# Three kinds of tile split into float16 pairs in SBUF and turned by DMA, in a decoder layer on one core

**Profile.** How to read it: one execution, slowest core, us unless ns; L and a number is a source line. 1 busy time by engine, 2 the same in 40 slices (tenths; PEclk the granted TensorE clock), 3 DMA queues, 4 the chain that set the end, 5 groups by cost and what they waited for, 6 DMA issues and landing times.

```text
span 641.8 us, 14312 instructions
## 1 busy us (share of the span) xinstructions
PE 610.5 (95%) x5356; PEld 414.8 (65%) x5356; DVE 522.9 (81%) x1376; ACT 417.3 (65%) x789; POOL 339.7 (53%) x472
## 2 busy tenths in 40 slices
...
DMA packets 31461, 45.63 MB, mean 71 GB/s; under 512 B 5664, under 2 KB 22560, under 8 KB 29856
## 3 DMA queue, kind: packets, MB, share of 16 engines
q1 hardware_dynamic: 30848, 44.20, 22.0%
...
## 4 chain that ended last, share of the span: by engine, by line
PE 58%; DVE 14%; SPq 9%; ACT 7%; DMA 4%; POOL 4%; issue 3%; POOLq 0%; ACTq 0%; DVEq 0%
PE ps_b L672 20%; PE ps_b L840 13%; PE ps_b L855 12%; SPq L634 8%; PE ps_b L746 4%; PE ps_b L767 3%; DVE ps_b L1118 3%; PE ps_b L776 2%; DMA st<-qk 2%; PE ps_b L729 2%; DVE qk L1100 1%; DMA hp<-in_sgT_dram 1%; ACT ps_b L950 1%; PE ps_b L725 1%; ACT ph L949 1%
## 5 line engine op out<-in xcount | busy, mean ns | idle before, releaser
L1320 POOL TENSOR_TENSOR ph<-p,ph 128x512 f16<-128x512 f32 x96 | 110.1, 1161 | 42.2 <-ACT ph L873 41.9
L1118 DVE CUSTOM_DVE_ANT_0 ps_b<-ps_b,future 128x256 f32<-128x256 f32 (+3 forms) x256 | 118.6, 518 | 14.4 <-PE ps_b L729 10.2
L840 PE MATMUL ps_b<-xqT,sg 128*128 128x256 f16 x1024 | 124.6, 272 | 0.1
L855 PE MATMUL ps_b<-sd,hp 128*128 128x512 fp8e4 x512 | 119.4, 379 | 0.0
L1316 POOL TENSOR_TENSOR hp<-gt,hp 128x512 f16<-128x512 f32 x64 | 73.7, 1159 | 86.3 <-ACT hp L873 86.0
L840 PEld LDWEIGHTS ps_b<-xqT,sg 128*128 128x128 fp8e4 x1024 | 98.2, 98 | 17.1 <-DVE gt L1231 0.7
L672 PE MATMUL ps_b<-xhl,wh 128*128 128x256 f16 x480 | 83.0, 273 | 0.8 <-DVE tops L1118 0.5
L855 PEld LDWEIGHTS ps_b<-sd,hp 128*128 128x128 f16 x512 | 49.0, 98 | 50.0 <-POOL hp L1316 0.7
L1277 POOL TENSOR_SCALAR_AFFINE_SELECT p<-p 128x256 f32<-128x256 f32 (+1 forms) x96 | 45.9, 490 | 49.9 <-ACT p L936 49.3
L936 ACT ACTIVATE p<-ps_b 128x512 f32<-128x512 f32 x96 | 54.7, 603 | 22.4 <-PE ps_b L746 21.8
L672 PE MATMUL ps_b<-xhl,wl 128*128 128x256 f16 x240 | 65.4, 272 | 0.0
...
## 6 DMA issues: line engine op xcount, KB each, us to landing
st<-qk SPq DMA_DIRECT2D x192, 64.0 KB, 2.0
...
```

The source lines that it names most:

```text
L840: ins = pe.matmul(ps[:, a * HALF:(a + 1) * HALF], sg[:, ("gg", "uu").index(name), c, ht * P:(ht + 1) * P], xqT[:, c, :], start=c == 0, sto ...
L855: ins = pe.matmul(ps[:, :], hp[:, (UNITS * s + n) % HP_SLOTS, h, a, t * P:(t + 1) * P], sd[:, ht, :], start=ht == h == 0, stop=ht == HT - ...
L1118: ins = dve.tensor_tensor_reduce(scores, scores, future[:, S - width:S], 1.0, -3e38, ALU.add, ALU.max, tops[:, g // 2, j:j + 1, g % 2, qt ...
L1320: pool.tensor_tensor(out_, in_, hi, ALU.subtract).then_inc(signal, 1)
```

**Timings so far.**

| What | Value |
|---|---|
| Time, median of 3 (lowest to highest) | 644.89 us (644.58 to 645.95) |
| The profiled execution: its time, its span | 643.53 us, 641.8 us |
| PE (TensorE matmuls) busy | 610.5 us, 95% |
| DVE (VectorE) busy | 522.9 us, 81% |
| ACT (ScalarE) busy | 417.3 us, 65% |
| POOL (GpSimd) busy | 339.7 us, 53% |
| Mean granted TensorE clock | 0.984 of full speed |
| DMA: bytes, mean rate | 45.63 MB, 71 GB/s |

**Task.**

```
x  = layernorm(x + attention(x))                 # 16 heads of 32, causal, float32, X is 4 x 512 x 512
E  = softmax((c Wq' + bq)(c Wk' + bk)')          # c = ctx, 4 x 512 x 256; E is 512 x 512 for each batch
x  = layernorm(x + x E')
xq = round(127 / max|r| * r) clipped, r = rms_norm(x)     # then divided by its scale
x  = layernorm(x + (silu(xq sign(Wg)') * (xq sign(Wu)')) sign(Wd)')
```

**Modification.** The 48 transposes of 128 x 512 tiles (16 of heads, 16 of rows, 16 of energies) are no longer made by TensorE. ScalarE rounds the float32 tile in SBUF to its high half, GpSimd subtracts to get the low half, and SyncE issues one DMA transpose that turns both halves (eight 128 x 128 blocks of float16) into the operand buffer. VectorE's 48 subtractions out of PSUM are gone, and so are the 48 uses of PSUM banks. Three SBUF buffers are new, 4 KB a partition each, and the scratch space of dynamic DMA is set to 4096. All six lists of steps are written anew; they are left out here.

```diff
+        ohl = sb("ohl", [P, 2, 2, S], F16)
+        rhl = sb("rhl", [P, 2, 2, S], F16)
+        ehl = sb("ehl", [P, 2, 2, S], F16)
...
+            def turn(dst, t, src, signal):
+                sp.dma_start_transpose(dst[:, :, :, t * P:(t + 1) * P].rearrange("p h c m -> p (h c) m"),
+                                       src.rearrange("p h n -> p (h n)")).then_inc(signal.sem, 16)
+
+            def turn_heads(s, t):
+                wait(sp, to_lo, s, t + 1)
+                wait(sp, o1_sum, s, 0)
+                wait(sp, e_exp, s // 2, T)
+                turn(oT, t, ohl[:, t, :, :], to_in[t])
+
+            def turn_rows(s, t):
+                wait(sp, tx_lo, s, t + 1)
+                wait(sp, x2_sum, s, 0)
+                wait(sp, cq_lo, s // 2, 2)
+                turn(x1T, t, rhl[:, t, :, :], tx_in[t])
+
+            def turn_energies(b, t):
+                wait(sp, ta_lo, b, t + 1)
+                wait(sp, x2_sum, 2 * b, 0)
+                turn(aT, t, ehl[:, t % 2, :, :], ta_in[t % 2])
...
-            def flip_energies(b, t):
-                wait(pe, e_norm, b, t + 1)
-                flip(("ta", b, t), e32[:, t % 2, :].rearrange("p (c q) -> p c q", c=C))
-
-            def flip_heads(s, t):
-                wait(pe, o_out, s, NG)
-                flip(("to", s, t), o[:, s % 2, :, t, :])
-
-            def flip_rows(s, t):
-                wait(pe, o1_sum, s, t + 1)
-                flip(("tx", s, t), rows[:, 2 * (s % 2) + t, :].rearrange("p (c q) -> p c q", c=C))
...
             def project_out(s, t):
                 wait_for(pe, w_lo, 13)
-                wait(pe, to_lo, s, t + 1)
+                wait(pe, to_in[t], s, 16)
...
             def cross(s, t):
-                wait(pe, ta_lo, s // 2, T)
-                wait(pe, tx_lo, s, t + 1)
+                for arrived in ta_in:
+                    wait(pe, arrived, s // 2, T // 2 * 16)
+                wait(pe, tx_in[t], s, 16)
...
             def flip_heads(s, t):
-                wait(act, o1_sum, s, 0)
-                wait(act, e_exp, s // 2, T)
-                flipped(("to", s, t), oT, to_hi)
+                wait(act, o_out, s, NG)
+                wait(act, to_in[t], s, 0)
+                split(ohl[:, t, 0, :].rearrange("p (g d) -> p g d", g=NG), o[:, s % 2, :, t, :], to_hi.sem)
...
-                "ta": lambda b, t: flipped(("ta", b, t), aT, ta_hi, ta_lo),
-                "to": lambda s, t: flipped(("to", s, t), oT, to_hi, to_lo),
-                "tx": lambda s, t: flipped(("tx", s, t), x1T, tx_hi, tx_lo),
...
+            def heads_low(s, t):
+                wait(pool, to_hi, s, t + 1)
+                low(ohl[:, t, 1, :].rearrange("p (g d) -> p g d", g=NG), o[:, s % 2, :, t, :],
+                    ohl[:, t, 0, :].rearrange("p (g d) -> p g d", g=NG), to_lo.sem)
```

More of the change, by code:

```diff
@@ L106 @@
[L106 to L110, removed]
+lw0.0 lw0.1 lw0.3 lw0.2 lw1.0 lw1.1 lw1.2 lw1.3 lc0 bi sm lx1 lw2.2 lw2.0 lw2.1 lw2.3 lw3 lg0 lg1 lr1 lr0 sk0.0.0.0
@@ new lines @@
+tx1.0.0 tx1.0.1 sh1.1.1 sk2.0.0.0 sk2.0.0.3 zn0.1.0 sk2.0.0.1 zn0.1.1 sk2.0.0.2 lr3 sk2.0.1.1 sk2.0.1.2 sk2.0.1.3
+sk2.0.1.0 to1.1.0 to1.1.1 sh2.0.0 lx6 tx1.1.0 tx1.1.1 sk2.1.0.0 sk2.1.0.1 sk2.1.0.3 sk2.1.0.2 sk2.1.1.3 sk2.1.1.0
+sk2.1.1.2 sk2.1.1.1 sh2.0.1 ta2.0 sh2.1.0 ta2.1 ta2.2 zn1.0.0 zn1.0.1 lr4 ta2.3 to2.0.0 lc3 to2.0.1 lx7 tx2.0.0
+tx2.0.1 sh2.1.1 sk3.0.0.2 sk3.0.0.1 sk3.0.0.3 sk3.0.0.0 zn1.1.0 zn1.1.1 lr5 to2.1.0 to2.1.1 sh3.0.0 sk3.0.1.1
+sk3.0.1.2 sk3.0.1.3 tx2.1.0 sk3.0.1.0 tx2.1.1 sk3.1.0.1 sk3.1.0.2 sk3.1.0.0 sk3.1.0.3 sh3.0.1 zn2.0.0 ta3.0 ta3.1
@@ new lines @@
+mx0.1.0.5@4 mx0.1.0.7@7 mx0.1.0.2@2 mx0.1.1.5@6 mx0.1.0.4@2 st0.0.1.1@1 mx0.1.1.3@2 mx0.1.1.1@4 mx0.1.1.4@1
+mx0.1.1.2@0 mx0.1.1.6@3 qk1.0.0@7 st0.0.2.0@2 st0.0.2.1@0 st0.0.3.1@1 st0.0.2.2@4 mx0.1.1.7@6 pv0.0.0.0@5 pv0.0.0.1@5
+pv0.0.0.2@5 st0.0.3.0@3 pv0.0.0.3@5 nm0.1.0@6 st0.0.3.2@2 pv0.0.1.0@0 qk1.0.1@7 mx0.1.2.7@6 mx0.1.2.0@5 mx0.1.3.1@3
+mx0.1.2.1@4 pv0.0.1.1@0 mx0.1.2.4@1 pv0.0.1.2@0 pv0.0.1.3@0 mx0.1.2.2@5 mx0.1.3.2@4 mx0.1.2.3@2 st0.1.0.0@7
+pv0.0.2.0@5 pv0.0.2.1@5 pv0.0.2.2@5 pv0.0.2.3@5 st0.1.0.3@0 st0.1.0.1@2 mx0.1.2.5@1 mx0.1.3.3@7 st0.1.1.1@2
@@ new lines @@
+mx0.1.3.0@1 mx0.1.2.6@5 st0.1.0.2@5 st0.1.0.4@6 st0.1.1.0@1 st0.1.0.5@3 mx0.1.3.4@4 st0.1.0.6@6 st0.1.1.4@1
+st0.1.1.6@2 pv0.0.3.0@5 st0.1.1.2@4 mx0.1.3.7@7 pv0.0.3.1@5 pv0.0.3.2@5 mx0.1.3.5@1 mx0.1.3.6@0 pv0.0.3.3@5
+pv0.1.0.0@1 pv0.1.0.1@1 qk1.0.2@0 nm0.1.1@6 en0.3@5 pv0.1.0.2@1 pv0.1.0.3@1 st0.1.1.3@4 st0.1.1.5@3 qk1.0.3@6
+pv0.1.1.0@4 pv0.1.1.1@4 st0.1.3.2@5 st0.1.2.0@3 st0.1.2.2@0 st0.1.2.5@7 pv0.1.1.2@4 pv0.1.1.3@4 st0.1.2.3@3
+st0.1.3.4@6 op0.0.0@2 st0.1.2.1@1 st0.1.3.1@0 st0.1.2.6@4 mx1.0.0.1@3 st0.1.2.4@1 st0.1.3.6@7 va1.0.1@2 mx1.0.0.0@4
@@ new lines @@
+st0.1.3.3@1 pv0.1.2.0@5 pv0.1.2.1@5 st0.1.3.0@4 pv0.1.2.2@5 pv0.1.2.3@5 va1.0.0@3 st0.1.3.5@6 mx1.0.1.2@0 mx1.0.0.2@4
+op0.0.1@5 mx1.0.1.1@4 pv0.1.3.0@1 pv0.1.3.1@1 mx1.0.1.0@6 pv0.1.3.2@1 pv0.1.3.3@1 xm0.0.0@4 nm1.0.0@1 mx1.0.2.0@0
+mx1.0.3.0@6 xm0.0.1@4 op0.1.0@1 op0.1.1@4 tq0.0.0@1 qk1.1.1@2 tq0.0.1@4 ib0@1 mx1.0.2.2@0 mx1.0.3.2@3 mx1.0.3.1@7
+mx1.0.2.1@5 gg0.0.1@4 gg0.0.2@1 gg0.0.3@5 uu0.0.0@0 gg0.0.0@6 qk1.1.0@7 nm1.0.1@6 xm0.1.0@3 uu0.0.1@7 xm0.1.1@6
+mx1.1.0.1@7 mx1.1.0.0@3 uu0.0.3@2 st1.0.0.0@6 uu0.0.4@1 st1.0.0.1@0 qk1.1.2@4 mx1.1.0.3@5 mx1.1.0.2@7 cp1.0@0 cp1.1@6
@@ new lines @@
+mx1.1.2.1@0 pv1.0.2.1@6 pv1.0.2.2@6 pv1.0.2.3@6 dn0.0.0.3@4 mx1.1.2.5@3 mx1.1.2.4@6 st1.0.3.1@0 st1.0.3.0@5 ib1@2
+dn0.0.1.3@1 mx1.1.3.1@0 st1.0.3.2@2 mx1.1.2.7@6 tq0.1.1@5 en1.3@3 mx1.1.2.6@1 va1.1.0@2 gg0.1.0@3 gg0.1.2@7 gg0.1.5@0
+uu0.1.0@2 uu0.1.1@3 gg0.1.1@6 pv1.0.3.0@2 pv1.0.3.1@2 uu0.1.2@1 gg0.1.3@5 mx1.1.3.4@4 pv1.0.3.2@2 pv1.0.3.3@2
+va1.1.1@6 mx1.1.3.2@1 mx1.1.3.3@2 uu0.1.3@7 gg0.1.4@3 dn0.1.0.0@2 nm1.1.0@7 mx1.1.3.5@6 mx1.1.3.6@5 op1.0.0@4
+qk2.0.0@3 st1.1.0.5@4 st1.1.1.3@5 st1.1.0.2@0 op1.0.1@7 st1.1.0.3@0 st1.1.0.6@3 st1.1.1.1@6 dn0.1.1.0@1 st1.1.0.0@7
@@ new lines @@
+xm1.0.0@7 mx2.0.0.0@4 va2.0.1@1 mx2.0.0.1@6 mx2.0.0.2@2 pv1.1.3.0@7 pv1.1.3.1@7 mx2.0.1.0@4 pv1.1.3.2@7 pv1.1.3.3@7
+mx2.0.1.2@6 mx2.0.1.1@5 va2.0.0@3 xm1.0.1@4 mx2.0.2.0@1 nm2.0.0@3 mx2.0.3.0@6 mx2.0.2.1@5 mx2.0.3.2@7 mx2.0.3.1@4
+mx2.0.2.2@2 op1.1.0@0 op1.1.1@3 st2.0.0.0@5 qk2.1.1@0 st2.0.0.1@6 qk2.1.0@2 st2.0.0.2@7 xm1.1.0@6 st2.0.1.0@2
+st2.0.1.2@7 qk2.1.2@4 qk2.1.3@6 mx2.1.0.0@4 mx2.1.0.1@2 mx2.1.0.2@0 st2.0.1.1@5 tq1.0.0@3 ib2@1 xm1.1.1@4 tq1.0.1@7
+mx2.1.0.3@6 mx2.1.0.5@3 mx2.1.1.4@0 mx2.1.0.4@1 mx2.1.0.6@4 gg1.0.0@7 uu1.0.0@2 uu1.0.2@6 mx2.1.0.7@1 gg1.0.1@5
@@ new lines @@
+mx2.1.1.1@3 mx2.1.1.0@4 cp2.0@7 cp2.1@2 uu1.0.1@4 pv2.0.0.0@5 pv2.0.0.1@5 mx2.1.1.3@3 mx2.1.1.5@1 pv2.0.0.2@5
+pv2.0.0.3@5 gg1.0.2@7 gg1.0.3@4 en2.0@2 dn1.0.1.0@5 nm2.0.1@7 uu1.0.3@2 mx2.1.1.2@4 gg1.0.4@6 dn1.0.0.0@2 st2.0.2.0@3
+st2.0.2.2@4 st2.0.3.0@7 dn1.0.1.1@5 st2.0.2.1@6 st2.0.3.1@1 uu1.0.4@3 gg1.0.5@6 mx2.1.2.0@7 mx2.1.1.6@4 mx2.1.1.7@3
+gg1.0.7@0 dn1.0.0.1@2 uu1.0.5@1 nm2.1.0@3 en2.1@4 gg1.0.6@6 uu1.0.7@7 mx2.1.2.3@3 en2.2@1 dn1.0.1.2@5 uu1.0.6@4
+mx2.1.2.2@6 mx2.1.2.1@1 dn1.0.0.2@2 st2.0.3.2@7 st2.1.0.0@4 mx2.1.2.4@1 pv2.0.1.0@0 pv2.0.1.1@0 pv2.0.1.2@0
@@ new lines @@
+mx2.1.3.0@6 st2.1.0.4@7 ib3@3 mx2.1.2.6@4 pv2.0.1.3@0 dn1.0.0.3@2 mx2.1.3.2@0 tq1.1.0@3 mx2.1.2.5@1 dn1.0.1.3@5
+st2.1.0.1@3 en2.3@1 mx2.1.2.7@4 va2.1.0@2 st2.1.0.2@7 mx2.1.3.3@4 mx2.1.3.1@1 pv2.0.2.0@5 pv2.0.2.1@5 pv2.0.2.2@5
+pv2.0.2.3@5 pv2.0.3.0@6 pv2.0.3.1@6 pv2.0.3.2@6 st2.1.0.5@1 pv2.0.3.3@6 va2.1.1@0 tq1.1.1@5 mx2.1.3.6@6 mx2.1.3.7@7
+mx2.1.3.4@4 mx2.1.3.5@2 st2.1.0.3@3 gg1.1.0@5 gg1.1.1@4 gg1.1.2@2 uu1.1.0@3 uu1.1.1@6 uu1.1.2@7 uu1.1.3@1 gg1.1.3@4
+gg1.1.4@3 st2.1.0.6@6 pv2.1.0.0@0 pv2.1.0.1@0 dn1.1.0.0@5 st2.1.1.5@6 pv2.1.0.2@0 pv2.1.0.3@0 op2.0.0@2 st2.1.1.4@1
@@ new lines @@
+st2.1.1.2@0 gg1.1.5@4 st2.1.1.3@2 uu1.1.4@7 dn1.1.0.1@5 op2.0.1@3 st2.1.1.6@4 gg1.1.7@6 uu1.1.5@3 st2.1.1.0@7
+st2.1.1.1@2 nm2.1.1@0 uu1.1.7@4 uu1.1.6@3 gg1.1.6@1 qk3.0.0@0 st2.1.2.0@1 st2.1.3.1@2 st2.1.2.5@7 pv2.1.1.0@6
+pv2.1.1.1@6 pv2.1.1.2@6 pv2.1.1.3@6 st2.1.2.1@4 st2.1.2.3@0 st2.1.2.2@1 xm2.0.1@3 st2.1.3.0@1 st2.1.3.2@6 st2.1.2.4@4
+st2.1.3.3@0 dn1.1.0.2@5 st2.1.3.5@1 st2.1.2.6@4 xm2.0.0@2 qk3.0.1@4 pv2.1.2.0@2 pv2.1.2.1@2 pv2.1.2.2@2 pv2.1.2.3@2
+st2.1.3.4@3 dn1.1.1.0@4 dn1.1.1.1@4 st2.1.3.6@2 dn1.1.1.2@4 tq2.0.0@0 dn1.1.0.3@5 ib4@0 tq2.0.1@3 qk3.0.2@1 uu2.0.0@5
@@ new lines @@
+gg2.0.5@3 gg2.0.1@0 gg2.0.0@1 mx3.0.1.0@2 gg2.0.3@6 uu2.0.1@7 dn1.1.1.3@4 mx3.0.1.2@5 gg2.0.2@0 uu2.0.3@7 mx3.0.0.0@4
+va3.0.0@1 uu2.0.2@4 pv2.1.3.0@0 pv2.1.3.1@0 pv2.1.3.2@0 pv2.1.3.3@0 va3.0.1@7 mx3.0.0.1@1 uu2.0.6@0 mx3.0.1.1@4
+mx3.0.0.2@6 gg2.0.4@1 uu2.0.5@7 uu2.0.4@6 qk3.0.3@2 nm3.0.0@5 op2.1.1@4 op2.1.0@5 st3.0.0.0@7 st3.0.1.2@2 st3.0.1.0@6
+st3.0.0.2@3 st3.0.0.1@1 gg2.0.6@7 qk3.1.1@4 qk3.1.0@6 xm2.1.0@0 mx3.0.3.2@6 mx3.0.2.2@4 mx3.0.3.0@7 gg2.0.7@3
+mx3.0.2.1@0 mx3.0.2.0@1 qk3.1.2@5 xm2.1.1@0 uu2.0.7@7 mx3.1.0.1@5 mx3.1.1.0@4 st3.0.1.1@3 dn2.0.1.0@1 tq2.1.0@7
@@ new lines @@
+dn2.0.0.0@2 mx3.0.3.1@7 mx3.1.0.5@0 mx3.1.0.0@3 dn2.0.0.1@2 dn2.0.0.2@2 nm3.0.1@5 mx3.1.0.2@3 mx3.1.0.3@6 mx3.1.0.4@7
```

(69 more changed lines are left out.)

355 lines of the change are left out of this document (124 added, 231 removed).

**Estimate beforehand.** The prediction took TensorE to bound the kernel, busy for 610.5 of 641.8 us. It summed 645 - 21 (TensorE's transposes) + about 4 (added latency and queue load) = 628 us, with 614 to 650 in 8 cases of 10.

**After the run.** New time over old: 0.9745, so faster.

The changed kernel takes 628.54 us (median of 4 runs, 626.35 to 631.59) against 644.74 us (644.45 to 645.95). The ratio is 0.9745, 95% interval 0.9723 to 0.9768: faster by 16.2 us. The profiled execution has a span of 626.8 us against 641.8.

A forecast was written before the change was run, and what follows sets the result against it.

The forecast's parts named there:

- 21 for TensorE: On TensorE: 48 tiles of four float32 transposes, 0.44 us of the chain each, save 21 us of its own time.
- about 4 for new waits: In the sum: about 4 us added for longer chains of turned tiles, partly hidden by feed-forward work, and for SyncE's queue.
- VectorE's relief of 33 us: On VectorE, second busiest at 81%: loses 48 subtractions of 0.68 us, 33 us; no term in the sum.
- can bear: On GpSimd: gains 48 subtractions of 1.16 us, 56 us, going from 53% to about 62% of the span.
- A DMA transpose: From SyncE's list: a 256 KB transpose inside SBUF, estimated at 3 to 5 us.
- in the last half, where little other work is left: On the chains of turned tiles late in the kernel: about 2 to 5 us expected lost there.
- about 4 us of feed-forward work: In TensorE's new list: about 4 us before the output product and about 4 more before the cross product hide most latency.
- A loss at SyncE's queue: On SyncE's list, issuing already 9% of the chain: transposes delay stacking copies behind them; some loss, not sized separately.
- the new lists hide the latency: In TensorE's new list: feed-forward work hides most of the 3 to 5 us by which each chain grows.
- The way in which the time could have ended higher: Transposes of 8 us or more, or holding SyncE several us: 30 us idle, near 655 us; chance of slower 0.26.

**Why the prediction was right.**

The prediction of 628 us, 645 less 21 for TensorE plus about 4 for new waits, met the measured 628.5 us. The main cause of the 16.2 us gained is TensorE's own time: with 192 transposes put back on TensorE alone, as idle work that nothing waits for, the changed kernel took 643.3 us, 14.8 us more and 0.22% below the kernel before.

Point by point:

- "TensorE bounds the kernel, 48 tiles at 0.44 us are 21 us." Right as work: its busy time fell by 22.2 us. As time this term was too large: with the transposes alone put back, 20.8 us of busy time cost 14.8 us, since the rest filled time in which TensorE had been idle (32.6 us instead of 38.5). On top of VectorE's load put back, the same transposes cost 11.0 us.
- VectorE's relief of 33 us was named and put at nothing in the sum. This step was mis-sized. With 48 reductions of 0.675 us put back on VectorE alone the kernel took 636.2 us, 7.7 us more; on top of TensorE's load the same reductions cost 4.1 us. VectorE was at 81% and is at 79%, close enough behind TensorE to delay it: with the reductions put back its share of the chain that ended last was 26% instead of 10%.
- GpSimd "can bear" 56 us. It gained 55.8 us and is 63% busy. With the low halves subtracted by VectorE instead, the kernel took 640.4 us, 11.9 us more, so GpSimd is the better place even at 1.16 us a tile against 0.69 (other places in VectorE's list were not tried). In the first batch it has a price, though: in one place of the chain a turned tile's subtraction waited 1.6 us for earlier ones on GpSimd.
- A DMA transpose was put at 3 to 5 us. It took 3.1 to 3.2 us at the median, and 7.2 to 8.3 us for the four energies tiles of the first batch, while 1 MB loads shared the DMA engines.
- The losses were sized at 4 us and placed wrongly. With TensorE's transposes and VectorE's reductions both put back as idle work the kernel took 646.5 us, 0.42% or 2.7 us above the kernel before: that is the price of the longer way, less what the new lists and the freed PSUM banks bring. TensorE's idle time grew by 7.2 us, of which 6.0 are waits for turned tiles (6.2 us instead of 0.2), but not "in the last half, where little other work is left": there it is 6.2 us against 6.8. From 40 to 160 us it went from 6.4 to 14.4 us. The prediction counted about 4 us of feed-forward work between the last weighing and its output product; in the last half TensorE had 7.4 us of it there, and 4.3 us between the output and the cross product, so the path was covered.
- A loss at SyncE's queue was expected. Each transpose holds it for 1.2 to 1.3 us at the median. No run shows what that costs: the queue's share of the chain that ended last fell from 9% to 5%, but was 9% again with only TensorE's transposes put back.
- That the new lists hide the latency was right, and it is what the gain hangs on: with the lists of before and the new way of turning the kernel took 714.5 us, 11% above the kernel before, and TensorE waited 47.9 us for turned tiles instead of 6.2.

So the mechanism was right, and that the sum comes out within 1 us is luck, since its errors offset each other. By ratios, the two reliefs together are worth 1.0042 - 0.9745 = 2.97%, 19.1 us, where 21 were counted for TensorE alone. Of these, TensorE's is 15.0 us and VectorE's 4.1 if the kernel is built back in one order, 11.0 and 8.1 in the other: TensorE's term was 6 to 10 us too large and VectorE's, put at nothing, 4 to 8 us too small. The longer way costs 2.7 us net, where 4 were counted. The way in which the time could have ended higher, transposes of 8 us or more or ones that hold SyncE for several us, occurred only in the first batch: its four energies tiles took 7.2 to 8.3 us to landing, and one held SyncE for 5.6 us. TensorE waited 1.3 us for turned energies in all.

The Trainium skill, in "DMA: Bandwidth & Descriptors", section "DMA Transpose (X-bar)", gives as a constraint on its type "2-byte (bf16, fp16) only (on the ucode-transpose path)". No run here tries another type. The change keeps to it: each issue moves the two float16 halves of one tile, 256 KB, and the bytes on the page rose by 58.20 - 45.63 = 12.57 MB, which is 48 times that.
